# Attention with relative positions: bias matmuls of a pair of tiles in the small tile's step, transposes and values one unit later

### Which function is being tuned?

```python
Q, K, V = (proj(Wq), proj(Wk), proj(Wv))
scores = jnp.einsum('bhqd,bhkd->bhqk', Q, K) / SCALE
idx = _rel_idx(s)                       # clip(k - q, -256, 256) + 256
scores = scores + jnp.einsum('bhqd,qkd->bhqk', Q, pek[idx]) / SCALE
scores = jnp.where(causal[None, None], scores, -jnp.inf)
attn = jax.nn.softmax(scores, axis=-1)
out = jnp.einsum('bhqk,bhkd->bhqd', attn, V)
out = out + jnp.einsum('bhqk,qkd->bhqd', attn, pev[idx])
x = _layernorm(x + out.transpose(0, 2, 1, 3).reshape(b, s, D) @ Wo.T)
x = _layernorm(x + (silu(x @ wg.T) * (x @ wu.T)) @ wd.T)
```

### What was edited?

Biases are computed at odd k only: those of tile k+3 in units 0 and 1 and those of tile k+4 in units 2 and 3, where each step had made the two halves of tile k+3 in units 0 and 2. SyncE stores both at odd k, one before and one after its loads of the step. The transposes of a head follow its scores by 7 units and no longer 6; the band's transposes, the values and the relative values each move one unit later. The read-outs of the same jobs move with them on ScalarE and VectorE.

```diff
-        BIAS_SLOTS = (0, 2)
-        P_LAG = 6
-        BAND_SLOTS = ((1, 3), (2, 3))
-        VALUE_SLOTS = ((0, 3), (1, 3), (2, 3))
-        REL_SLOT = (3, 3)
+        P_LAG = 7
+        BAND_SLOTS = ((2, 3), (3, 3))
+        VALUE_SLOTS = ((1, 3), (2, 3), (3, 3))
+        REL_SLOT = (0, 4)
...
+        def bias_jobs(k):
+
+            return ((0, k + LEAD, 0), (1, k + LEAD, 1), (2, k + LEAD + 1, 0), (3, k + LEAD + 1, 1)) if k % 2 else ()
+
         def plan(k, first, last):
...
-                if ok(k + LEAD) and u in BIAS_SLOTS:
-                    jobs.append(("bias", u, k + LEAD, BIAS_SLOTS.index(u), None))
+                jobs += [("bias", u, kb, c, None) for at, kb, c in bias_jobs(k) if at == u and ok(kb)]
...
+            def save_bias(r, kb):
+                sp.wait_ge(b_evac, 2 * (TILES * r + kb) + 2)
+                n = run_of(q_block(kb))
+                rows = bias_scr[kb % 4, P:P + P * (n + P)].rearrange("(q c) -> q c", c=n + P)
+                sp.dma_start(rows[:, 0:n], moved_bias(kb)).then_inc(b_saved[kb % 2], 16)
...
-                    if ok(k + LEAD):
-                        par = (k + LEAD) % 2
-
-                        sp.wait_ge(b_evac, 2 * TILES * r + 2 * (k + LEAD) + 2)
-                        n = run_of(q_block(k + LEAD))
-                        rows = bias_scr[(k + LEAD) % 4, P:P + P * (n + P)].rearrange("(q c) -> q c", c=n + P)
-                        sp.dma_start(rows[:, 0:n], moved_bias(k + LEAD)).then_inc(b_saved[par], 16)
+                    if k % 2 and ok(k + LEAD):
+                        save_bias(r, k + LEAD)
...
+                    if k % 2 and ok(k + LEAD + 1):
+                        save_bias(r, k + LEAD + 1)
...
-                        if u == REL_SLOT[0] and ok(k - 3) and k >= 0:
-                            relative(r, k - 3)
+                        if u == REL_SLOT[0] and ok(k - 4) and k >= 0:
+                            relative(r, k - 4)
...
-                        if u == REL_SLOT[0] and ok(k - 3) and k >= 0:
-                            act.wait_ge(o_mm, T - 2)
-                            if ok(k - 5):
-                                act.wait_ge(stored[(k - 3) % 2], pair(r, k - 5))
-                            act.activation(o_t[:, (k - 3) % 2], o_ps[:, 0:P], ACT.Copy).then_inc(o_evac, 1)
+                        if u == REL_SLOT[0] and ok(k - 4) and k >= 0:
+                            act.wait_ge(o_mm, T - 3)
+                            if ok(k - 6):
+                                act.wait_ge(stored[k % 2], pair(r, k - 6))
+                            act.activation(o_t[:, k % 2], o_ps[:, 0:P], ACT.Copy).then_inc(o_evac, 1)
```

### Where does the old version spend its time?

The page is one execution under the profiler, slowest core; times in us unless marked ns, Lnnn a source line. Parts: engine busy times, 40 slices in busy tenths (PEclk is TensorE's granted clock), DMA queues, the critical chain, the costliest instruction groups (busy, mean ns, idle before and its releaser), DMA issues. The chain is left out here.

```text
span 5690.6 us, 143051 instructions
## 1 busy us (share of the span) xinstructions
PE 5152.2 (91%) x49460; PEld 3349.3 (59%) x49460; DVE 3768.7 (66%) x8777; ACT 3493.0 (61%) x7512; POOL 1837.6 (32%) x2516
## 2 busy tenths in 40 slices
PE   8977889989988889989889988998989799999999
PEld 5544556656655566566556656665665555665665
DVE  4556777777777777777777777777777555555554
ACT  4436787777777777777787777777777411111111
POOL 3443333333333333333333333333333111111111
PEclk9998999999999999999999999999999899999999
DMA  7888999999999999999999999999999411111111
GB/s 223 254 241 264 311 308 314 316 310 313 307 314 302 313 310 312 306 313 312 302 312 316 312 297 312 312 314 308 311 312 313 158 59 59 59 59 57 55 53 38
DMA packets 653784, 1417.28 MB, mean 249 GB/s; under 512 B 64004, under 2 KB 362088, under 8 KB 640872
## 3 DMA queue, kind: packets, MB, share of 16 engines
q1 hardware_dynamic: 653160, 1409.10, 77.3%
HBM read 737.46 MB, written 671.35 MB: 248 GB/s over the span
## 5 line engine op out<-in xcount | busy, mean ns | idle before, releaser
L792 ACT ACTIVATE a_prob<-a_neg_s,a_neg_max 128x384 f32<-128x384 f32 (+1 forms) x1792 | 1073.7, 599 | 261.4 <-DVE a_neg_max L841 232.9
L513 DVE COPY a_p_t<-a_t_ps 128x512 f32<-128x512 f32 (+3 forms) x1536 | 953.6, 621 | 229.5 <-PE a_t_ps L756 229.1
L689 PE MATMUL a_s_ps<-a_k,a_q 96*128 96x512 bf16 (+3 forms) x3072 | 857.7, 334 | 178.5 <-ACT a_far L796 166.2
L756 PE MATMUL a_t_ps<-a_ident,a_prob 128*128 128x128 f32 x5120 | 910.1, 278 | 78.8 <-DVE a_p_t L513 68.6
L841 DVE CUSTOM_DVE_ANT_1 a_neg_s<-a_s_ps,a_bias,a_far_neg 128x384 f32<-128x384 f32 x1280 | 791.1, 618 | 237.2 <-DVE a_far_neg L835 237.2
L835 DVE TENSOR_REDUCE a_far_neg<-a_s_ps 128x1 f32<-128x640 f32 (+4 forms) x1280 | 704.6, 550 | 302.0 <-POOL a_bias L664 176.4
L799 ACT ACTIVATE a_b_out<-a_t_ps 128x512 f32<-128x512 f32 (+1 forms) x1024 | 581.3, 568 | 369.6 <-PE a_t_ps L699 365.0
L717 PE MATMUL a_o_ps<-a_p_t,a_v 128*32 128x128 f32 x18432 | 786.2, 281 | 0.2 <-ACT a_o_t L804 0.2
L799 ACT ACTIVATE a_p_t<-a_t_ps 128x512 f32<-128x512 f32 (+3 forms) x1536 | 669.0, 436 | 137.2 <-PE a_t_ps L756 118.7
L796 ACT ACTIVATE a_far<-a_s_ps,a_neg_max 128x640 f32<-128x640 f32 (+4 forms) x1280 | 725.6, 567 | 0.0
L756 PEld LDWEIGHTS a_t_ps<-a_ident,a_prob 128*128 128x128 f32 x5120 | 607.1, 141 | 167.9 <-DVE a_p_t L513 153.0
(11 more groups left out here) (99 smaller groups left out, 6639.1 us busy)
## 6 DMA issues: line engine op xcount, KB each, us to landing
a_bias<-bias_scr SPq DMA_DIRECT2D x448, 576.0 KB, 6.4
prob_scr<-a_prob SPq DMA_DIRECT2D x448, 576.0 KB, 6.9
bias_scr<-a_b_out SPq DMA_DIRECT2D x448, 512.0 KB, 4.9
a_band<-prob_scr SPq DMA_DIRECT2D x448, 512.0 KB, 5.8
qk_scr<-p_parts SPq DMA_DIRECT2D x256, 192.0 KB, 3.4
v_scr<-p_v_out SPq DMA_DIRECT2D x256, 128.0 KB, 2.2
a_v<-v_scr SPq DMA_DIRECT2D x64, 512.0 KB, 6.9
attn_scr<-a_o_t SPq DMA_DIRECT2D x512, 64.0 KB, 6.5
```

What stands on the lines that cost most here:

```text
L513: copy(p_t[par][:, head, blocks[0] * P:(blocks[-1] + 1) * P], bank[:, 0:len(blocks) * P]) \
L689: mm = pe.matmul(s_ps[:, u % 2, c:e], q_s[0:ROWS, g, u, qb * P:(qb + 1) * P], k_s[0:ROWS, g, u, c:e], start=True, stop=True)
L756: mm = pe.transpose(bank[:, n * P:(n + 1) * P], prob_block(kk, head, b), ident[:, :])
L792: e = act.activation(near_prob(k, u, near(qb)), neg_s[:, u % 2, 0:w].rearrange("p (b c) -> p b c", c=P), ACT.Exp, bias=neg_max[:, u:u + 1] ...
```

### How fast was the old version?

| | before |
|---|---|
| time, median of 3 | 5697.15 us (5695.01 to 5705.42) |
| profiled execution, its own time | 5692.29 us |
| its span | 5690.6 us |
| mean granted TensorE clock | 0.988 of full speed |
| TensorE busy | 5152.2 us, 91% |
| TensorE weight loads | 3349.3 us, 59% |
| VectorE busy | 3768.7 us, 66% |
| ScalarE busy | 3493.0 us, 61% |
| GpSimd busy | 1837.6 us, 32% |
| DMA traffic | 1417.28 MB |

### What was predicted before the run?

The prediction took in-order TensorE as nearly full, the gain bounded by its idle time. Per 1000 us, 28 us regained less about 12 given back leaves 16, or 63 us over about 3930 us: 5635 us, range 5560 to 5715.

### Faster or slower?

The edit saved 2.4% of the run time.

| | before | after |
|---|---|---|
| median, same chip | 5701.28 us (5695.01 to 5711.39) | 5559.89 us (5554.04 to 5566.09) |
| ratio of times | 1 | 0.976, 95% interval 0.9744 to 0.9775 |
| profiled execution, its span | 5692.29 us, 5690.6 us | 5554.04 us, 5552.3 us |
| granted TensorE clock | 0.988 | 0.990 |
| DMA traffic | 1417.28 MB | 1417.28 MB |

The change is 141 us faster, 2.4%. That lies just outside the range given (5560 to 5715) and is more than twice the forecast gain.

A forecast was written before the change was run, and what follows sets the result against it.

The forecast's parts named there:

- What bounds the kernel: TensorE in program order, so the gain is bounded by its idle time: Attention stage: TensorE runs in program order, nearly full; its work stays, and it idles about 100 us per 1000 us.
- Two bias evictions leave ScalarE's queue in the large step, so exponentials follow sooner and scores wait less: Large step: two 568 ns evictions, 1.14 us, move to the small step, where ScalarE idles 83.7 us per 1000 before them.
- 28 us per 1000 us regained: TensorE in attention: half of its waits for far exponentials (38.4 us per 1000) and ScalarE's band eviction (17.6) returns.
- 12 us per 1000 given back for a fuller TensorE in the small step and for exponentials that wait for transposes: Attention: about 12 us per 1000 lost to a fuller small step and exponentials waiting for transposes one unit later.
- The net of 16 us per 1000, 63 us: Attention stage: 28 regained less about 12 given back, 16 us per 1000 over about 3930 us, is 63 us.
- VectorE will wait less for the masked bias: VectorE in attention: part of its 44.0 us per 1000 waiting for the masked bias should go.
- The strongest way to the other side: exponentials held up by transposes, or DMA at its limit: ScalarE held 0.3 us in each of 256 pairs, or DMA delaying the bias as much: 5775 us; chance of slower 0.24.

### Why was the prediction right on the side and wrong on the size and part of the path?

The main cause of the outcome: TensorE, which runs in program order and was nearly full, stands less at the points where it waits for another engine's read-out of a PSUM bank, be it to use the bank again or to use what was copied. Per tile its idle time fell from 0.785 to 0.541 us (370.3 us over 471.7 tiles, 264.6 over 489.0), 125 us over 512 tiles of a gain of 141 us. Added one after another, the parts of the change gave: biases out of the large tile's step alone 47 us; transposes 7 units behind their scores as well, 51 us more; the band one unit later as well, 42 to 52 us more. Without the moved biases, the transposes, band, values and relative values one unit later (the later unit, below) cost 24 us.

- *What bounds the kernel: TensorE in program order, so the gain is bounded by its idle time.* Right: the work stayed (TensorE busy 5152.2 and 5135.0 us) and most of the gain came out of waits.

- *Two bias evictions leave ScalarE's queue in the large step, so exponentials follow sooner and scores wait less.* This step failed as the main cause, although its sign came out in the full change (the scores' wait for the far exponentials went from 143.1 to 90.5 us in 3700 us). With the biases moved and nothing else, that wait rose to 240.9 us. With the later unit alone, and two thirds of ScalarE's time for the large step's bias evictions taken out, the kernel gained 38 of the 156 us that separate it from the full change (5715.5 to 5677.9 us, against 5559.9). Taking out a third of TensorE's time for the same bias matmuls gave 4 to 10 us more (5674.3 us). An estimate from these runs, if time scales with what was taken out: the rest of both engines' time would give 30 to 40 us of the 114 that are left. The other 70 us or more go with the places of the jobs; this is argued and was not shown by a run that changed the banks alone. The stores of the bias, which the change also regroups, were not tried apart from them.

- *Why places matter.* A job waits for the read-out of its bank's last user, and the order of the jobs decides which engine that is. With the later unit alone, the first bias job of a large step takes the bank of a large head's first transposes, which VectorE copies only after a maximum (0.42 to 0.82 us and 0.62 us), and after waiting for the masked bias before that. TensorE waited 121.9 us there in 3700 us. With the biases moved and the transposes 7 units behind, but the band in its old units, the first transposes of a large step take a bank of VectorE in the same way: 81.5 us, and 140.8 us in a run with the values and relative values later too. (In the first of these two another 206 us stand before the small tile's first transposes, in the large step's last unit; they take the bank that VectorE reads out for the last large head. The full change has 56 us there.) One such wait (start us, us, engine, line, operation, idle before and releaser), behind a wait of VectorE of 2.69 us for the masked bias:

```profile
2011.21 0.56 DVE L840 TENSOR_REDUCE a_far_neg<-a_s_ps 128x1 f32<-128x384 f32 x1 [2.69 <-POOL a_bias L669]
...
2012.50 0.69 DVE L515 COPY a_p_t<-a_t_ps 128x512 f32<-128x512 f32 x1
...
2013.24 0.33 PE L761 MATMUL a_t_ps<-a_ident,a_far 128*128 128x128 f32 x1 [1.29 <-DVE a_p_t L515]
```

In the full change the two banks that a large step takes first were last read out by ScalarE, and VectorE's bank is needed one unit later: TensorE waits 0.3 us there in 3700 us, although VectorE is late for the masked bias more often than before.

- *28 us per 1000 us regained.* The two waits on ScalarE were each taken at half. That for the band's eviction, 64.8 us in 3700, went wholly, by the seventh unit of the transposes: 5644.1 to 5593.1 us once the biases had been moved, while band and relative matmuls stood where they had. The waits before the bias matmuls, 42.3 us in 3700, went too and were in no term.

- *12 us per 1000 given back for a fuller TensorE in the small step and for exponentials that wait for transposes.* Right in size, wrong in kind. Waits before transposes rose by 0.10 us a tile (14 us per 1000), all for VectorE's copies. ScalarE's exponentials waited 4.6 us for transposes in 3700 us, 10.3 us before.

- *The net of 16 us per 1000, 63 us.* The term that was mis-sized: measured 141 us over the same stage, 36 per 1000. The band's later unit, worth 42 to 52 us, had no term at all. With the band's old units put back, TensorE waited 285 us for VectorE's copies in 3700 us, against 131 us, and nearly all of that difference stands before the first transposes of the large step (140.8 against 0.3 us).

- *VectorE will wait less for the masked bias.* Failed: 151.4 us became 256.2 us in 3700 us. With only the biases moved it was 20.5 us, so the moved biases do help by themselves. In the full change the load of the next bias took 6.7 us from issue to landing, where it had taken 6.4 before and 6.2 with only the biases moved, and reached VectorE late more often. Whether the shorter steps or the regrouped stores do this was not tried.

- *The strongest way to the other side: exponentials held up by transposes, or DMA at its limit.* Neither came. But the seventh unit was no free choice: with the values later and the transposes still 6 units behind, the kernel took 6121.6 us, because copies then wait until value matmuls release their buffer (714.9 us on VectorE).

One reading misleads here. The Trainium skill says ("Perfetto Trace Analysis", Identifying the Most-Contended Engine) that matmul busy time is a bad measure of how close a kernel is to its limit, because matmuls are pipelined, and says to use the busy share of weight loads, and the arithmetic rate reached, in its place. The trace agrees where only the biases moved: the kernel became 47 us faster, while in 3700 us the matmuls' busy time fell from 3329.7 to 3315.0 us and TensorE's idle time per tile rose from 0.785 to 0.806 us; the weight loads' busy time rose from 2223.9 to 2262.8 us. It does not show the next 51 us, of the seventh unit: 2263.1 us. So neither sum splits the gain over its parts, and the 125 us above are a reading of the whole change alone.

The same page (Matmuls) advises that independent groups rotate through banks so that an eviction overlaps the next group's matmuls. The kernel did so already, over three banks; what these runs add is that the wait depends on which engine reads out the bank that a job inherits.

### What carries over to other kernels?

In a rotation of few banks, write down for each job which engine reads out the bank that it inherits and what stands before that read-out in the engine's queue; moving a job also moves these pairings: putting the band alone one unit later took a wait of 140.8 us before the large step's first transposes away, and 52 us off the kernel. Count every wait of the in-order engine, and not only those that the change aims at. When a change has several shifts, time them in each other's presence: two shifts here gave -47 and +24 us alone and -141 together, and one of them was safe only with another (6121.6 us without it).

### What did the runs show of the hardware?

With both bias stores of a pair in one step they took longer to land with no byte more. DMA issues after (KB each, median us from issue to landing):

```profile
a_bias<-bias_scr SPq DMA_DIRECT2D x448, 576.0 KB, 6.7
prob_scr<-a_prob SPq DMA_DIRECT2D x448, 576.0 KB, 6.8
bias_scr<-a_b_out SPq DMA_DIRECT2D x448, 512.0 KB, 6.9
```

The store of the bias had landed after 4.9 us before, and takes 6.6 us with only the biases moved. In the kernel that took 6121.6 us, with the same grouping of the stores but 280 GB/s over that stretch, it took 5.1 us, so the grouping is not all of it. The DMA engines were busy 0.98 of 500 to 4200 us at 321 GB/s, against 0.96 at 310 GB/s; a share of 0.96 before was thus no ceiling on throughput, which still rose by 3.5%.
